# One core: the expert layer's first product from three fp32r products of parts, with the order of its stage changed

### What does this kernel compute?

```python
def _sage_layer(x, src, dst, Wl, bl, Wr, a):          # 3 times, D = 512
    agg = segment_sum(x[src], dst, num_segments=n)
    agg = agg / maximum(deg, 1.0)[:, None]
    out = agg @ Wl + bl + x @ Wr
    return where(out >= 0, out, a * out)

def _moe_forward(xf, Wr, br, W1, b1, W2, b2):         # E = 8 experts, F = 64, K = 2
    probs = softmax(xf @ Wr + br)
    vals, idx = top_k(probs, K)
    cw = (one_hot(idx, E) * vals[..., None]).sum(axis=1)
    for e in range(E):
        h = relu(xf @ W1[e] + b1[e])
        out += cw[:, e:e+1] * (h @ W2[e] + b2[e])

x = x + sage3(layernorm(x))        # x: 10000 x 512 fp32, 20000 edges sorted by dst
x = x + moe_forward(layernorm(x))
```

### What does the change do?

The expert stage's x @ W1 becomes three fp32r products (xhs with up_high, xls with up_low, xcs with up_cross), with a multiplication of the PSUM bank by 1 + 1/4096 on ScalarE ahead of the third. The router is made of the same xhs and xls against the gate weights split in two (16 columns, whose halves VectorE adds). The parts of x come from the transposed tile: the high one on ScalarE in place of the plain copy, the other two on VectorE. Gate and relu move from one VectorE operation to eight ScalarE operations, one for each expert, and the second product is taken two tiles behind the router in place of one. For room, z of nodes' tiles 0 to 13 goes to DRAM during the last layer's segment stage and comes back in the expert stage, which therefore takes tiles 14 to 78 first; W1 is loaded and split during that segment stage. The loops over expert tiles are unrolled. At the starts of layers 1 and 2 the third tile's transposes come earlier, Wr is loaded in four row blocks that are waited for one by one, and the first of the splits of Wl comes after the mend's sums.

```diff
+        xhs = nc.alloc_sbuf_tensor_at("xhs", [P, 2, D], F32R, offset=wy_at)
+        xls = nc.alloc_sbuf_tensor_at("xls", [P, 2, D], F32R, offset=wy_at + 8 * D)
+        xcs = nc.alloc_sbuf_tensor_at("xcs", [P, 2, D], F32R, offset=hw_at)
...
+        def node_of(k):
+
+            return k + AWAY if k < NT - AWAY else k - (NT - AWAY)
+
+        def place(k):
+
+            return k + AWAY if k < NT - AWAY else k - (NT - AWAY) + AWAY
...
+            def make_room():
+
+                for a in range(0, AWAY, 2):
+                    for s in range(2):
+                        sp.wait_ge(z_sb[s], (LAYERS - 1) * uses(s) + a // 2 + 1)
+                    sp.dma_start(z_d[a * P:(a + 2) * P].rearrange("(t p) d -> p t d", p=P), res[:, a:a + 2, :])\
+                      .then_inc(z_st, 16)
+                sp.wait_ge(z_st, 16 * (AWAY // 2))
+                for e in range(X):
+                    sp.dma_start(up_raw[:, :, e * F:(e + 1) * F], W1[e].rearrange("(c p) f -> p c f", p=P))\
+                      .then_inc(up_in, 16)
+
             for l in range(LAYERS):
+                if l + 1 == LAYERS:
+                    make_room()
...
+            def bring_back():
+
+                for s in range(2):
+                    sp.wait_ge(o_st[s], 16 * (AWAY // 2))
+                sp.dma_start(res[:, AWAY:2 * AWAY, :], z_d.rearrange("(t p) d -> p t d", p=P)).then_inc(z_back, 16)
+
+            for k in range(4, NT):
+                load_own(k)
+                if k >= 6:
+                    store_out(k - 6)
+                if k == 2 * AWAY:
+                    bring_back()
...
+            def first_z(l):
+                pe.wait_ge(z_sb[0], l * uses(0))
+                for q in range(C):
+                    pe.wait_ge(wz_row[q], 16 * l)
+                    mm = pe.matmul(psZ(l, 0), part(0, q), wz[:, q, :], start=(q == 0), stop=(q == C - 1))
+                mm.then_inc(z_ps[0], 1)
...
-            def x_turn(i, c):
-                t, s, n = at(i, c, 2)
+            def x_turn(k):
+                s, n = k % 2, k // 2
                 pe.wait_ge(xn_ready[s], LAYERS * uses(s) + n + 1)
-                pe.wait_ge(xT_sb[s], n)
+                pe.wait_ge(xd_set[s], (LAYERS - 1) * uses(s) + n)
                 transposes(psT[s], rows[:, 2 + s, :], xT_ps[s])
 
...
+            def router(k):
+                s, n = k % 2, k // 2
+                pe.wait_ge(ex_high[s], n + 1)
+                pe.wait_ge(ex_low[s], n + 1)
+                if k > 0:
+                    pe.wait_ge(lg_sb[1 - s], (k - 1) // 2 + 1)
+                for q in range(C):
+                    pe.matmul(psM[:, 0:2 * X], xhs[:, s, q * P:(q + 1) * P], wg2[:, q, :], start=(q == 0), stop=False)
+                for q in range(C):
+                    mm = pe.matmul(psM[:, 0:2 * X], xls[:, s, q * P:(q + 1) * P], wg2[:, q, :], start=False,
+                                   stop=(q == C - 1))
+                mm.then_inc(lg_ps[s], 1)
+
+            def up_parts(k):
+                s, n = k % 2, k // 2
+                pe.wait_ge(hb_set[s], n)
+                for q in range(C):
+                    pe.matmul(psY[s][:, :], xhs[:, s, q * P:(q + 1) * P], up_high[:, q, :],
+                              start=(q == 0), stop=False, skip_group_check=True)
+                for q in range(C):
+                    mm = pe.matmul(psY[s][:, :], xls[:, s, q * P:(q + 1) * P], up_low[:, q, :],
+                                   start=False, stop=(q == C - 1), skip_group_check=True)
+                mm.then_inc(ll_ps, 1)
+
+            def up_across(k):
+                s, n = k % 2, k // 2
+                pe.wait_ge(xd_set[s], (LAYERS - 1) * uses(s) + n + 1)
+                pe.wait_ge(wide[s], (LAYERS - 1) * uses(s) + n + 1)
+                for q in range(C):
+                    mm = pe.matmul(psY[s][:, :], xcs[:, s, q * P:(q + 1) * P], up_cross[:, q, :],
+                                   start=False, stop=(q == C - 1), skip_group_check=True)
+                mm.then_inc(y_ps[s], 1)
+
...
-            for i in turns(pe, PAIRS - 1, True):
-                for c in (1, 2):
-                    start = isinstance(i, int) and c == 1
-                    x_turn(i, c + 1)
-                    router(i, c)
-                    hidden_turn(i, c - 1, start)
-                    up(i, c)
-                    down(i, c - 1, start)
-
...
+            for k in range(NT):
+                if k + 1 < NT:
+                    x_turn(k + 1)
+                router(k)
+                up_parts(k)
+                if k == 2:
+                    pe.wait_ge(wz_in, 32)
+                    pe.wait_ge(b2_back, 16)
+                if k >= 2:
+                    down(k - 2)
+                up_across(k)
+                if k >= 1:
+                    hidden_turn(k - 1)
+            down(NT - 2)
+            hidden_turn(NT - 1)
+            down(NT - 1)
...
-                act.dma_start(wz[:, :, :], Wr[l].rearrange("(c p) n -> p c n", p=P)).then_inc(wz_in, 16)
+                for q in range(C):
+                    act.dma_start(wz[:, q, :], Wr[l][q * P:(q + 1) * P, :]).then_inc(wz_row[q], 16)
...
-            def take_xT(i, c):
-                t, s, n = at(i, c, 2)
+            def x_top(k):
+                s, n = k % 2, k // 2
                 act.wait_ge(xT_ps[s], LAYERS * uses(s) + n + 1)
                 act.wait_ge(y_ps[s], LAYERS * uses(s) + n)
-                copy(xTs[:, s].rearrange("p c n -> p (c n)"), psT[s][:, :], xT_sb[s])
-
...
+            def up_wide(k):
+                s, n = k % 2, k // 2
+                act.wait_ge(ll_ps, (LAYERS - 1) * NT + k + 1)
+                act.activation(psY[s][:, :], psY[s][:, :], ACT.Copy, scale=1.0 + 1.0 / STEP).then_inc(wide[s], 1)
+
+            def gated(k):
+                s, n = k % 2, k // 2
+                act.wait_ge(hb_set[s], n + 1)
+                act.wait_ge(cw_set[s], n + 1)
+                for e in range(X):
+                    h = outs[:, 2 + s, e * F:(e + 1) * F]
+                    g_ = act.activation(h, h, ACT.Relu, scale=sm[:, s, CW + e:CW + e + 1])
+                g_.then_inc(hg_sb[s], 1)
+
...
+            norm(0)
+            norm(1)
+            x_top(0)
+            for k in range(NT):
+                if k >= 2:
+                    take_hT(k - 2)
+                if k + 1 < NT:
+                    x_top(k + 1)
+                exps(k)
+                if k >= 1:
+                    gated(k - 1)
+                up_wide(k)
+                if k + 2 < NT:
+                    norm(k + 2)
+            take_hT(NT - 2)
+            gated(NT - 1)
+            take_hT(NT - 1)
...
+            def split_gate():
+                dve.wait_ge(small_in, 32)
+                link(copy(wg2[:, :, 0:X], wgs[:, :, :]))
+                dve.tensor_tensor(wg2[:, :, X:2 * X], wgs[:, :, :], wg2[:, :, 0:X].bitcast(F32), ALU.subtract)\
+                   .then_inc(wg_set, 1)
+
+            def split_up(q, again):
+
+                raw, low_, cross_ = up_raw[:, q, :], row(up_low, q), row(up_cross, q)
+                if not again:
+                    dve.wait_ge(up_in, 16 * X)
+                    if q == 0:
+                        split_gate()
+                    link(dve.tensor_scalar(up_cross[:, q, :], raw, UNDER, None, ALU.mult))
+                    link(dve.tensor_tensor(up_low[:, q, :], raw, cross_, ALU.subtract))
+                else:
+                    link(dve.tensor_tensor(up_high[:, q, :], raw, low_, ALU.subtract))
+                    link(dve.scalar_tensor_tensor(up_cross[:, q, :], cross_, -1.0 / STEP, low_, ALU.mult, ALU.add))
+                    dve.tensor_scalar(up_low[:, q, :], low_, STEP, None, ALU.mult).then_inc(up_set, 1)
+
+            def x_parts(k):
+                s, n = k % 2, k // 2
+                dve.wait_ge(y_ps[s], LAYERS * uses(s) + n)
+                dve.wait_ge(ex_high[s], n + 1)
+                dve.tensor_tensor(xls[:, s, :], psT[s][:, :], xhs[:, s, :].bitcast(F32), ALU.subtract)\
+                   .then_inc(ex_low[s], 1)
+                dve.wait_ge(ex_low[s], n + 1)
+                dve.scalar_tensor_tensor(xcs[:, s, :], xls[:, s, :].bitcast(F32), -(1.0 + STEP), psT[s][:, :],
+                                         ALU.mult, ALU.add).then_inc(xd_set[s], 1)
+
+            def hidden(k):
+                s, n = k % 2, k // 2
+                dve.wait_ge(y_ps[s], LAYERS * uses(s) + n + 1)
+                dve.wait_ge(hT_ps[s], n)
+                if k == 0:
+                    dve.wait_ge(bvec_in, 16 * (LAYERS + 1))
+                dve.tensor_tensor(outs[:, 2 + s, :], psY[s][:, :], bvec[:, :], ALU.add).then_inc(hb_set[s], 1)
+
+            def experts(k, ahead=True, own=True):
...
                     k_lg = step(dve.scalar_tensor_tensor(gate(LG), psM[:, 0:X], -1.0, bgs[:, :],
                                                          ALU.mult, ALU.subtract))
+                    after(k_lg)
```

(174 more changed lines are left out.)

55 lines of the change are left out of this document (30 added, 25 removed).

### Where does the old version spend its time?

How to read it: one execution, slowest core, us unless ns; L and a number is a source line. 1 busy time by engine, 2 the same in 40 slices (tenths; PEclk the granted TensorE clock), 3 DMA queues, 4 the chain that set the end, 5 groups by cost and what they waited for, 6 DMA issues and landing times.

```text
span 2685.2 us, 39728 instructions
## 1 busy us (share of the span) xinstructions
PE 2625.3 (98%) x9195; PEld 1506.2 (56%) x9195; DVE 1805.6 (67%) x5090; ACT 1272.2 (47%) x2681; POOL 990.5 (37%) x1054
## 2 busy tenths in 40 slices
PE   7999999999999999999999999999899999999999
PEld 3444445554688855555588855555455555555554
DVE  5555555554899955555699955555477777777775
ACT  2222245554588855555388855555122222222222
POOL 2222255553344445554233335555122222222221
PEclk9999999999999999999999999999999999999999
DMA  4444378887355568887355558888422222222221
GB/s 133 133 133 133 118 224 270 266 271 229 100 164 164 164 214 263 274 263 257 97 164 165 164 181 273 263 274 263 145 78 82 82 86 90 82 82 85 87 85 48
DMA packets 200943, 446.57 MB, mean 166 GB/s; under 512 B 34383, under 2 KB 34695, under 8 KB 200836
## 3 DMA queue, kind: packets, MB, share of 16 engines
q0 software_dynamic: 64928, 207.55, 27.2%
q10 hardware_dynamic: 69168, 126.12, 12.9%
q1 hardware_dynamic: 66740, 111.54, 11.9%
HBM read 238.50 MB, written 207.11 MB: 166 GB/s over the span
## 4 chain that ended last, share of the span: by engine, by line
PE 94%; DMA 2%; DVE 2%; ACT 1%; issue 1%; SPq 0%; POOL 0%; DVEq 0%; POOLq 0%; ACTq 0%
PE psY L590 11%; PE psH L570 10%; PE psY L570 10%; PE psM L698 9%; PE psY L698 9%; PE psH L698 8%; PE psT L564 6%; PE psY L604 5%; PE psY L612 5%; PE psY L621 5%; PE psS L710 4%; PE psS L711 4%; PE psM L570 2%; PE psH L590 1%; PE psS L564 1%; PE psH L799 1%
## 5 line engine op out<-in xcount | busy, mean ns | idle before, releaser
L498 POOL DMA_INDIRECT rows<-y_rows,lists x471 | 485.4, 1031 | 475.7 <-PE psS L711 355.0
L1175 DVE TENSOR_TENSOR lows<-rows,highs 128x512 fp32r<-128x512 f32 x471 | 326.2, 693 | 374.1 <-ACT highs L832 366.6
L505 POOL DMA_INDIRECT rows<-sum_rows,nodeI x237 | 296.0, 1249 | 329.7 <-DVE rows L1183 295.7
L832 ACT ACTIVATE outs<-psS 128x512 f32<-128x512 f32 x471 | 279.8, 594 | 284.5 <-PE psS L711 284.0
L832 ACT ACTIVATE highs<-rows 128x512 fp32r<-128x512 f32 x471 | 294.8, 626 | 143.5 <-ACT outs L832 109.7
L710 PE MATMUL psS<-highs,sel 128*128 128x512 f32 x471 | 348.7, 740 | 7.2 <-ACT outs L832 7.2
L479 POOL TENSOR_TENSOR st<-st,small 128x1 f32<-128x1 f32 x158 | 89.9, 569 | 664.1 <-DVE st L1075 664.1
L590 PE MATMUL psY<-wy,res 128*128 128x512 f32 x632 | 286.6, 596 | 0.7 <-ACT res L832 0.7
L570 PE MATMUL psY<-wy,xTs 128*128 128x512 f32 x632 | 285.2, 594 | 0.0
L570 PE MATMUL psH<-wz,hTs 128*128 128x512 f32 x632 | 284.2, 592 | 0.7 <-ACT hTs L832 0.7
L698 PE MATMUL psM<-wz,res 128*128 128x512 f32 x544 | 255.5, 592 | 0.0
(11 more groups left out here) (166 smaller groups left out, 4109.7 us busy)
## 6 DMA issues: line engine op xcount, KB each, us to landing
sum_rows<-outs ACTq DMA_DIRECT2D x471, 256.0 KB, 3.7
y_rows<-outs SPq DMA_DIRECT2D x237, 256.0 KB, 2.0
rows<-in_x POOLq DMA_DIRECT2D x78, 256.0 KB, 2.9
outs<-in_x SPq DMA_DIRECT2D x78, 256.0 KB, 2.6
out_rows<-res SPq DMA_DIRECT2D x78, 256.0 KB, 2.0
rows<-y_rows,lists POOLq DMA_INDIRECT x471, 4.2
rows<-sum_rows,nodeI POOLq DMA_INDIRECT x237, 3.5
wy<-in_L_gnn_Wl SPq DMA_DIRECT2D x3, 1024.0 KB, 7.3
```

The lines of the kernel that those rows point to most:

```text
L498: pool.indirect_dma_start(out=rows[:, t % RING, :], out_offset=None, in_=y_d, in_offset=bass.IndirectOffsetOnAxis(ap=col(srcT, t), axis=0) ...
L505: pool.indirect_dma_start(out=rows[:, s, :], out_offset=None, in_=s_d, in_offset=bass.IndirectOffsetOnAxis(ap=col(nodeI, t), axis=0), boun ...
L832: act.activation(o, i_, ACT.Copy).then_inc(signal, 1)
L1175: dve.tensor_tensor(lows[:, t % RING, :], rows[:, t % RING, :], highs[:, g, :].bitcast(F32), ALU.subtract)\
```

### How fast was the old version?

| | |
|---|---|
| time, median of 3 | 2687.99 us (2687.64 to 2690.53) |
| profiled execution, its span | 2686.95 us, 2685.2 us |
| PE busy | 2625.3 us (98%) |
| DVE, ACT, POOL busy | 1805.6 us (67%), 1272.2 us (47%), 990.5 us (37%) |
| chain that ended last | PE 94%, DMA 2%, DVE 2%, ACT 1% |
| PE's waits: for wz at the start of layers 1 and 2's z | 8.0 us in 2 |
| PE's wait for normalised rows at the start of the experts | 8.0 us in 1 |
| PE's granted clock, 2000 to 2600 us | 1.00 of full speed |

### What was expected?

TensorE bounds the expert stage, but a loop of waits was to hold a tile at 9.0 us: about 20 us gained there, about 24 us in all, 2664 us. Predicted 2662 us, 8 times in 10 between 2630 and 2684 us.

### Did it help?

New time over old: 0.978, so faster.

The time went from 2689.23 us to 2629.91 us (medians of 4 runs each, 2628.89 to 2630.86 after), a ratio of 0.978 with a 95% interval of 0.9763 to 0.9797.

The account below looks back on a forecast made before the run.

Parts of the forecast that it names:

- a loop of waits comes first: Expert stage: router, moments, GpSimd, normalisation and next transposes form a loop that sets a tile at 9.0 us, gaining 0.25 us.
- the old loop's 8.8 us: Expert stage: the loop's length read from the kernel before, with about 0.45 us of slack beside the hand-over.
- the added operation: Expert stage, VectorE: the second operation on the logits adds about 0.2 us to the loop.
- TensorE's tile without waits: Expert stage: by TensorE's own work a tile falls by 0.7 us to about 8.55 us, 55 us over 79 tiles.
- Half of two waits of 8.0 us: Outside the tiles: about half the waits for wz and the first normalised rows goes away, 8 us.
- the later second product: End of the expert stage: a last tile two behind gives back some 3 us.
- the stores of z and the split of W1: Segment stage: VectorE's splits of W1 and the stores of z may cost 0 to 4 us.

### Why the prediction had the direction, and too little of the gain

Forecast was 2662 us (its sum gave 2664), with 2630 to 2684 us as the range; it took 2629.91 us, 59 us less than before. A tile gained 0.57 us where 0.25 us was forecast, 25 us over 79 tiles, and the starts of the stages gave some 9 us more than forecast.

- **Main cause of the outcome.** TensorE's own work sets an expert tile, before and after, and the three fp32r products are shorter than the fp32 one: 2.96 us in the changed kernel against 3.51 us in the same kernel with that product alone put back to fp32. That kernel took 2677.0 us in place of 2629.91 us: 47 of the 59 us. It is 10.2 us faster than the kernel before (2687.15 us), which is what all the other edits give together, and its tile of 9.32 us is no shorter than the 9.28 us of before. In the changed kernel a tile went from 9.28 to 8.71 us, 43.0 us over 75 tiles.
- **The step that failed: "a loop of waits comes first", 9.0 us a tile.** The prediction let a loop (router, logits and moments on VectorE, GpSimd, normalisation on ScalarE, next transposes, next router) set a tile, in place of TensorE's own work. The loop was rightly drawn: two more GpSimd powers in it, 1.25 us, made a tile 9.28 us with TensorE waiting. But in the changed kernel it is only 8.0 us, and 0.78 us pass between the normalised rows and their transposes. So the gain of a tile was not cut to 0.25 us; it was 0.57 us. The mistake was to carry the old loop's 8.8 us over and add to it, where the change shortened three of its pieces. GpSimd's multiplication fell from 0.73 to 0.18 us. From the logits to the end of the moments it was 4.72 us (2303.93 to 2308.65) and not 5.0 us, the 4.84 us of before with 0.2 us for the added operation: with the loops of the kernel before unrolled, and nothing else, this piece took 4.52 us, so the added operation did cost 0.2 us and unrolling gave back 0.32 us. From the transposes to the router it was 0.36 us (2302.50 to 2302.86) in place of 0.49 us. Together that is 1.0 us, the distance from 9.0 to 8.0 us.
- **Why GpSimd's multiplication got shorter.** Before, VectorE's gate, both of whose sources lie in SBUF, ran at the same time, and the multiplication ended 0.06 us after it. The gate left VectorE; what runs there now reads PSUM. With an unread gate operation put back at that place the multiplication took 0.415 us on average and again ended 0.06 us after VectorE's. The Trainium skill, "SBUF — State Buffer", section "SBUF: two separate sides", says that a VectorE operation with two SBUF inputs and a GpSimd operation that reads SBUF exclude each other, and that the one that starts first holds the other off for its whole length; the 0.73, 0.18 and 0.42 us agree. No time hung on it here: the kernel with the spare gate took 2632.3 us in one run.
- **TensorE's tile without waits: 8.55 us forecast, 8.71 us measured.** A group of four fp32r matmuls that follows another kind of product took 1.02 us and not 0.92 us, so the three were 2.96 us and not 2.76 us, and the router 0.89 us and not 0.8 us. The transposes ahead of the router took 0.13 us less.
- **Starts and end.** Half of two waits of 8.0 us was forecast, 8 us. The change gave 11.7 us by the last product of z, and the start of the experts 5.6 us. With the edits of the two layers' starts alone the kernel before took 2678.45 us, 9.5 us less. The waits for the weights Wr fell from 8.0 to 2.2 us. The forecast had no term for the clock behind these waits: after standstills of 3.98 and 3.97 us the z product that followed took 5.24 and 6.23 us at a granted clock of 0.67 and 0.56 of full speed, between TensorE's levels of 1.2 and 2.4 GHz, and in the changed kernel, with waits of at most 1.00 us, 3.93 and 3.97 us at 1.00. At the start of the experts TensorE's wait for normalised rows fell from 8.0 to 3.4 us; VectorE's first logits had waited 4.34 us for the load of a bias that they do not use, and no longer do. That edit was not tested alone, but the gain is not the product's: with the product put back and the rest of the change kept, the third tile's router came 18.8 us earlier than before (1944.44 us against 1963.19 us). From the 78th tile's router to the end 4.3 us were lost, where 3 us were forecast for the later second product. For the stores of z and the split of W1, 0 to 4 us were allowed; at most about 2 us are seen.
- **What did not limit.** VectorE's 7.6 us of busy time left 0.96 us of wait for the router, and it took a further operation of 0.68 us a tile at no more than 4 us of kernel time (2632.3 and 2633.86 us, one run each). Unrolling the loops of the kernel before changed nothing: 2688.57 us, ratio 1.0004.

### What carries over to other kernels?

A loop of waits read from the kernel before is not a constant of the changed one: list its pieces, and for each ask what ran beside it and whether the change takes that away. When the busiest engine shows no wait and a loop has only half a microsecond to spare, give both results a share of the range, the engine's own work as the first. Edits that fill the waits at a stage's start are worth adding up wait by wait, with what the clock does behind each: here they gave 17 us beside the 43 us of the tiles.

### What did the runs show beyond that?

Four fp32r matmuls of 128x512 took 0.91 us right after another such group and 1.02 to 1.03 us after the router or the product's bias, in the tile shown. Eight activations of 128x64 with a scale of their own took 2.01 us on ScalarE, where one of 128x512 takes about 0.6 us; it cost nothing here, as ScalarE is busy 4.8 us of 8.71 us. In the kernel before, VectorE's loop works out addresses in registers, and every second tile showed 0.18 us of issue time ahead of the x operation (37 of 79); with the loop unrolled none did, and the kernel's time stayed the same.
